# Slot selection moved into the dynamics product, and a reordered opening, in a dynamic depthwise 3x3 convolution

**Trace summary.** How to read it: one execution, slowest core, us unless ns; L and a number is a source line. 1 busy time by engine, 2 the same in 40 slices (tenths; PEclk the granted TensorE clock), 3 DMA queues, 4 the chain that set the end, 5 groups by cost and what they waited for, 6 DMA issues and landing times.

```text
span 270.7 us, 9000 instructions
## 1 busy us (share of the span) xinstructions
PE 237.2 (88%) x3506; PEld 183.5 (68%) x3506; DVE 236.0 (87%) x569; ACT 213.4 (79%) x386; POOL 227.5 (84%) x258
## 2 busy tenths in 40 slices
PE   0018997997999999999999999999999999999991
PEld 0014784785868686868677777868686877778670
DVE  2737789799999999999999999999999999755645
ACT  2116877698898989989898989898998989899520
POOL 0044266969999999999999999999999999999982
PEclk9999999799999999999999999999999999999999
DMA  7999901298498979799897979797979744444466
GB/s 262 336 404 426 402 30 68 110 338 372 170 353 324 353 296 367 282 357 351 292 399 261 385 278 381 298 362 290 372 277 374 319 177 178 176 178 174 179 274 251
DMA packets 10371, 77.64 MB, mean 287 GB/s; under 512 B 1265, under 2 KB 1496, under 8 KB 2648
## 3 DMA queue, kind: packets, MB, share of 16 engines
q1 hardware_dynamic: 10328, 77.06, 74.4%
HBM read 39.31 MB, written 37.75 MB: 285 GB/s over the span
## 4 chain that ended last, share of the span: by engine, by line
POOL 65%; issue 14%; PE 12%; DMA 4%; DVE 2%; SPq 1%; ACT 0%; POOLq 0%; DVEq 0%; ACTq 0%
POOL outs L841 46%; POOL inv_std L798 9%; PE conv_ps L426 7%; DMA gates<-gate 4%; PE conv_ps L432 2%; POOL tap L832 2%; POOL roots L824 1%; POOL avg L812 1%; POOL moments L808 1%; POOL square L806 1%; PE conv_ps L488 1%; POOL moments L803 1%; POOL numbers L822 1%; DVE outs L576 1%; SPq L314 1%
## 5 line engine op out<-in xcount | busy, mean ns | idle before, releaser
L426 PE MATMUL conv_ps<-xs,taps 64*64 64x448 f32 x1536 | 226.2, 555 | 2.5 <-DVE taps L550 1.5
L841 POOL TENSOR_TENSOR outs<-outs,linear 128x1152 f32<-128x1152 f32 x63 | 166.1, 2645 | 1.6 <-DVE outs L576 1.4
L432 PE MATMUL conv_ps<-xs,taps 64*64 64x128 f32 x1536 | 122.0, 273 | 0.0
L426 PEld LDWEIGHTS conv_ps<-xs,taps 64*64 64x64 f32 x1536 | 107.6, 134 | 20.3 <-issue 7.0
L576 DVE SCALAR_TENSOR_TENSOR outs<-xs,beta,conv_ps 128x576 f32<-128x576 f32 x128 | 102.6, 802 | 16.9 <-PE conv_ps L426 16.6
L713 ACT ACTIVATE linear<-xs,slope 128x576 f32<-128x576 f32 x128 | 109.4, 858 | 3.2 <-POOL outs L841 3.2
L432 PEld LDWEIGHTS conv_ps<-xs,taps 64*64 64x64 f32 x1536 | 102.1, 134 | 12.3 <-issue 6.1
L523 DVE BATCH_NORM_STATS2 pieces<-xs 128x6 f32<-128x64 f32 (+1 forms) x256 | 102.6, 451 | 5.1 <-DMA xs<-x 5.1
L688 ACT ACTIVATE xs<-xs,shift 128x594 f32<-128x594 f32 x128 | 99.4, 780 | 0.0
L798 POOL TENSOR_TENSOR inv_std<-numbers,minus_half 128x8 f32<-128x8 f32 x16 | 26.4, 1648 | 4.5 <-ACT dev_mean L694 4.5
L543 DVE TENSOR_TENSOR taps<-dyn_ps,tap 128x1512 f32<-128x1512 f32 (+1 forms) x19 | 27.9, 1481 | 2.1 <-POOL tap L832 2.1
(11 more groups left out here) (59 smaller groups left out, 153.7 us busy)
## 6 DMA issues: line engine op xcount, KB each, us to landing
xs<-x SPq DMA_DIRECT2D x30, 1188.0 KB, 11.0
out<-outs SPq DMA_DIRECT2D x30, 1152.0 KB, 5.2
xs<-x SPq DMA_DIRECT2D x4, 594.0 KB, 5.6
out<-outs SPq DMA_DIRECT2D x3, 576.0 KB, 2.9
out<-outs SPq DMA_DIRECT2D x2, 288.0 KB, 2.6
cst<-const SPq DMA_DIRECT2D x1, 248.0 KB, 7.0
w1s<-w1r SPq DMA_DIRECT2D x1, 115.9 KB
gates<-gate SPq DMA_DIRECT2D x1, 8.0 KB
```

The costliest lines, as they stand in the source:

```text
L426: return nc.tensor.matmul(tile(i, g, taken)[:, START:BANK], taps[given, i % 2, at:at + HALF], xs[given, i % XBUFS, g, 0:PAIRED, 1 + shift: ...
L432: return nc.tensor.matmul(tile(i, g, half)[:, BANK:END], taps[half, i % 2, at:at + HALF], xs[half, i % XBUFS, g, PAIRED:BLOCKS, 1 + shift: ...
L841: nc.gpsimd.tensor_tensor(tile, tile, linear[:, PAIR * k:PAIR * (k + 1)].rearrange("p g n -> p (g n)"), ALU.add).then_inc(out_ready, 1)
```

**Starting point.**

| | before |
|---|---|
| median of 3 runs | 272.12 us (271.8 to 272.37) |
| profiled execution | 272.44 us, span 270.7 us |
| PE busy | 237.2 us (88%) |
| DVE (VectorE) busy | 236.0 us (87%) |
| ACT (ScalarE) busy | 213.4 us (79%) |
| POOL (GpSimd) busy | 227.5 us (84%) |
| chain that ended last | POOL 65%, issue 14%, PE 12%, DMA 4% |
| mean granted TensorE clock | 0.992 |

**Reference program.**

```python
def _gn(v, G=32, eps=1e-05):            # one channel per group
    g = v.reshape(B_, G, C_ // G, H_, W_)
    m = jnp.mean(g, axis=(2, 3, 4), keepdims=True)
    s = jnp.var(g, axis=(2, 3, 4), keepdims=True)
    return ((g - m) / jnp.sqrt(s + eps)).reshape(v.shape)

def _L0_conv_ref(x, w1, b1, fscale, conv_bias):
    avg = x.mean(axis=(2, 3))
    dyn = avg @ w1.T + b1               # w1: (C*9, C)
    wk = jax.nn.sigmoid(dyn).reshape(b * c, 1, K, K)
    y = lax.conv_general_dilated(xf, wk, ..., padding=[(1, 1), (1, 1)], feature_group_count=b * c)
    y = y.reshape(b, c, h, w) + conv_bias[None, :, None, None]
    return (x - y) * fscale[None, :, None, None] * x + y

x = x + _L0_conv_ref(_gn(x), L0_conv_w1, L0_conv_b1, L0_conv_fscale, L0_conv_conv_bias)
```

**Patch.**

- The dynamics product had 4 columns for each tap, one for each slot, with additive rows of -1e30 for the three slots that are not the partition's own; after the sigmoid the reduction `own_taps` summed over slots and the constant centre. Now the averages are copied into `avg_rows` so that only the columns of the own slot are filled (stride 129, the rest zeroed once), and four accumulated products of 72 columns each, one for each slot, give the own taps directly. `own_taps` is gone; in `dynamics_first` and `dynamics_second` 4 matmuls of 288 columns become 16 of 72.
- The -1 of the centre tap goes into the band and the signs of the weights (`turn_weights` on ScalarE, once, which waits for the weights and stands ahead of the first image's negative mean): 1 - 2 near the centre times the sigmoid of the negated sum.
- In the opening `gates` is loaded ahead of the constants and the first image in 8 transfers rather than 4; the first image's counts, moments and average columns are on VectorE; more products that keep TensorE busy; the bn_stats of image 1 are put in two runs of four tiles around the first average columns.
- The places of the statistics chain in the orders of images 0, 1 and 2 differ; from image 3 on they are as before, but for `own_taps`.

```diff
-WARM = 240
-
-START_AHEAD, AHEAD = 4, 6
+WARM = 176
+
+AHEAD = 6
...
-FIRST_LOADS = 4
+FIRST_LOADS = 8
...
+    near = ((slot[:, None] == m % SLOTS) & (np.abs(row[:, None] - m // SLOTS) <= 1)).astype(np.float32)
+    band = np.stack([near, near, near], axis=1)
+    band[:, 1] -= 2 * ((slot[:, None] == m % SLOTS) & (row[:, None] == m // SLOTS))
...
+    giver_of = np.full(PARTS, TAPS)
+    giver_of[:TAPS * C] = np.arange(TAPS * C) // C
+    giver_of[TAPS * C:INPUTS] = np.arange(TAPS)
+    put("turn", 1.0 - 2.0 * (giver_of[:, None] == np.arange(TAPS)))
...
-        w1s = sb("w1s", [INPUTS, GROUPS * SETS * SLOTS])
+        w1s = sb("w1s", [PARTS, SLOTS, GROUPS * SETS])
...
-        avg_rows = sb("avg_rows", [INPUTS, PARTS])
-        sig = sb("sig", [PARTS, GROUPS * SETS, SLOTS + 1])
-        less_one = sb("less_one", [PARTS, GROUPS * SETS])
+        avg_rows = sb("avg_rows", [PARTS, SLOTS * (PARTS + 1)])
+        sig = sb("sig", [PARTS, GROUPS * SETS])
...
             load_first()
+            sp.dma_start(gates[:].rearrange("p a g -> p (a g)"), gate).then_inc(gates_loaded, 16)
             sp.dma_start(cst[:], const).then_inc(consts_loaded, 16)
-            sp.dma_start(w1s[:], w1r).then_inc(params_loaded, 16)
-            sp.dma_start(gates[:].rearrange("p a g -> p (a g)"), gate).then_inc(params_loaded, 16)
+            sp.dma_start(w1s[:].rearrange("p s t -> p (s t)"), w1r).then_inc(weights_loaded, 16)
...
+            def rows_of(rows, s, cols):
+                return avg_rows[rows, s * PARTS + cols.start:s * PARTS + cols.stop]
+
             def averages_whole(j):
+                pe.wait_ge(last_columns_set, 1)
                 pe.wait_ge(avg_cols_ready, j + 1)
                 nc.tensor.matmul(avg_ps, avg_cols[TOP], const_of("phase")[TOP],
                                  start=True, stop=True).then_inc(avg_rows_done, 1)
 
             def dynamics_whole(j):
                 pe.wait_ge(constants_set, 1)
+                pe.wait_ge(weights_turned, TAPS)
                 pe.wait_ge(avg_rows_ready, j + 1)
-                nc.tensor.matmul(dyn_ps[:, 0:GROUPS * SETS * SLOTS], avg_rows[:], w1s[:],
-                                 start=True, stop=True).then_inc(dyn_done, 1)
+                for s in range(SLOTS):
+                    ins = nc.tensor.matmul(sums_ps, rows_of(slice(0, INPUTS), s, slice(0, PARTS)), w1s[0:INPUTS, s],
+                                           start=s == 0, stop=s == SLOTS - 1)
+                ins.then_inc(dyn_done, 1)
...
             def dynamics_first(j):
                 at_least(pe, matrices_ready, matrix_steps(j))
                 pe.wait_ge(avg_rows_ready, j + 1)
-                for cols in (TOP, BOTTOM):
-                    nc.tensor.matmul(dyn_ps[cols, 0:GROUPS * SETS * SLOTS], avg_rows[TOP, cols], w1s[TOP],
-                                     start=True, stop=False).then_inc(dyn_half, 1)
+                for s in range(SLOTS):
+                    for cols in (TOP, BOTTOM):
+                        nc.tensor.matmul(sums_ps[cols], rows_of(TOP, s, cols), w1s[TOP, s],
+                                         start=s == 0, stop=False).then_inc(dyn_half, 1)
 
             def dynamics_second(j):
-                pe.wait_ge(dyn_half, 2 * j)
-                for cols in (TOP, BOTTOM):
-                    nc.tensor.matmul(dyn_ps[cols, 0:GROUPS * SETS * SLOTS], avg_rows[HALF:INPUTS, cols], w1s[HALF:INPUTS],
-                                     start=False, stop=True).then_inc(dyn_done, 1)
+                rest = slice(HALF, INPUTS)
+                pe.wait_ge(dyn_half, 2 * SLOTS * j)
+                for s in range(SLOTS):
+                    for cols in (TOP, BOTTOM):
+                        nc.tensor.matmul(sums_ps[cols], rows_of(rest, s, cols), w1s[rest, s],
+                                         start=False, stop=s == SLOTS - 1).then_inc(dyn_done, 1)
...
+            MEAN = {1: (0, 1), 2: (0, 14), 3: (1, 11)}
+            SPREAD = {1: (0, 3), 2: (1, 2), 3: (1, 15)}
+            AVERAGES = {1: (0, 9), 2: (1, 6), 3: (2, 4)}
+            DYNAMICS = {1: (0, 11), 2: (1, 8), 3: (2, 6)}
...
+            first = xs[:, 0, 0].rearrange("p k w -> p (k w)")
+            pe.wait_ge(first_loaded[0], 16)
+            for g in range(GROUPS + 1):
+                at_least(pe, pieces_done, g)
+                keep_warm(first[:, 0:PARTS], first[:, 0:WARM], 1)
+            pe.wait_ge(consts_loaded, 16)
+            still = (const_of("average"), cst[:, 0:WARM])
             mean_whole(0)
+            keep_warm(*still, 1)
             spread_whole(0)
-            keep_warm(3)
-            pe.wait_ge(last_columns_set, 1)
+            keep_warm(*still, 4)
+            pe.wait_ge(r_ready, 1)
+            keep_warm(*still, 1)
             averages_whole(0)
-            pe.wait_ge(params_loaded, 32)
+            keep_warm(*still, 1)
             dynamics_whole(0)
-            keep_warm(2)
-            mean_whole(1)
-            keep_warm(1)
+            keep_warm(*still, 2)
+            pe.wait_ge(sig_ready, 1)
+            keep_warm(*still, 1)
+            pe.wait_ge(tap_ready, 1)
+            keep_warm(*still, 1)
...
-            def own_taps(j):
-                dve.wait_ge(sig_ready, j + 1)
-                nc.vector.tensor_reduce(less_one[:], sig[:], AX_X, ALU.add).then_inc(less_one_ready, 1)
-
...
+            def first_count():
+                dve.wait_ge(pieces_done, GROUPS)
+                nc.vector.tensor_scalar(pieces[:, 0, :, 1], pieces[:, 0, :, 1], const_of("counts"), None,
+                                        ALU.mult).then_inc(counted_ready, 1)
+
+            def first_moments():
+                dve.wait_ge(rows_done, 1)
+                dve.wait_ge(neg_mean_ready, 1)
+                nc.vector.tensor_tensor(moments[:, 0], row_stats[:, 0, :, 0], neg_mean_of(0), ALU.add).then_inc(dev_ready, 1)
+                dve.wait_ge(dev_ready, 1)
+                nc.vector.tensor_tensor(square[:], moments[:, 0], moments[:, 0], ALU.mult).then_inc(square_ready, 1)
+                dve.wait_ge(square_ready, 1)
+                nc.vector.tensor_tensor(moments[:, 1], row_stats[:, 0, :, 1], square[:], ALU.add).then_inc(moments_ready, 1)
+
+            def first_averages():
+                dve.wait_ge(zstats_copied, 2)
+                dve.wait_ge(r_ready, 1)
+                nc.vector.tensor_tensor(avg[:], dev_mean[:], inv_std[:, 0], ALU.mult).then_inc(avg_ready, 1)
+                dve.wait_ge(avg_ready, 1)
+                nc.vector.tensor_tensor(avg_cols[:, 0:TAPS * C].rearrange("p (a g) -> p a g", g=GROUPS),
+                                        const_of("spread")[:, 0:TAPS * C].rearrange("p (a g) -> p a g", g=GROUPS),
+                                        avg[:].unsqueeze(1).to_broadcast([PARTS, TAPS * SLOTS, GROUPS]),
+                                        ALU.mult).then_inc(avg_cols_ready, 1)
...
             dve.wait_ge(consts_loaded, 16)
+            first_count()
+            rows(0)
             nc.vector.tensor_copy(band_ps, const_of("band")).then_inc(constants_set, 1)
-            rows(0)
             nc.vector.tensor_copy(avg_cols[:, TAPS * C:], const_of("spread")[:, TAPS * C:]).then_inc(last_columns_set, 1)
+            first_moments()
             dve.wait_ge(neg_f_ready, 1)
             nc.vector.reciprocal(inv_neg_f[:], neg_f).then_inc(inv_ready, 1)
-            nc.vector.tensor_copy(sig[:, :, SLOTS], const_of("centre")).then_inc(centres_filled, 1)
-            for g in range(GROUPS):
+            for g in range(4):
                 bn(1, g)
-            dve.wait_ge(centres_filled, 1)
-            own_taps(0)
+            first_averages()
+            for g in range(4, GROUPS):
+                bn(1, g)
+            dve.wait_ge(tap_ready, 1)
+            last_column(0)
+            first_matrices(0, 1)
             rows(1)
-            first_matrices()
-            for g in range(START_AHEAD):
+            first_matrices(1, PAIRS)
+            for g in range(3):
                 bn(2, g)
...
                 if i == 0:
-                    for g in range(START_AHEAD - 1):
-                        bn(2, START_AHEAD + g)
+                    for g in range(5):
                         product(0, g)
-                    bn(2, GROUPS - 1)
-                    product(0, 3)
+                        bn(2, 3 + g)
+                    product(0, 5)
                     rows(2)
-                    bn(3, 0)
-                    product(0, 4)
-                    own_taps(1)
-                    bn(3, 1)
-                    product(0, 5)
+                    matrices(1)
+                    for g in range(6, GROUPS):
+                        bn(3, g - 6)
+                        product(0, g)
                     bn(3, 2)
-                    matrices(1)
-                    product(0, 6)
                     bn(3, 3)
-                    product(0, 7)
-                    for g in range(4, AHEAD):
-                        bn(3, g)
+                elif i == 1:
```

(110 more changed lines are left out.)

104 lines of the change are left out of this document (44 added, 60 removed).

**Effect.** New time over old: 0.9838, so faster.

| | before | after |
|---|---|---|
| median | 272.12 us (271.71 to 272.69, 13 runs) | 268.96 us (266.17 to 271.72, 13 runs) |
| ratio | | 0.9838, 95% interval [0.9807, 0.9869] |
| profiled execution | 272.44 us, span 270.7 us | 269.07 us, span 267.2 us |

By the ratio the change makes the kernel 1.6% faster (4.4 us), by the two medians 1.2% (3.2 us): the ratio leaves out the four slowest executions of the kernel after (270.8 us and more, with a mean granted clock of 0.978 to 0.993 where the other nine have 0.994 to 0.997), the median doesn't. The scatter itself is news: 1.0 us before, 5.6 us after.

The account below looks back on a forecast made before the run. GpSimd was taken to bound the full pipeline, VectorE the stretch up to 65 us. Convolution about 4.2 us earlier (about 2.5 of the wait plus 1.7) gave 272.1 - 4.2 = 267.9 us, 8 in 10 between 264.0 and 271.0.

Parts of the forecast that it names:

- GpSimd bounds an image at 14.58 us and the slot mechanism doesn't change that: Full pipeline: waits stay on GpSimd, 14.58 us per image; the change takes nothing from GpSimd, so no gain from image 3.
- The gates' late landing costs the opening its wait of 5.64 us, and loading them earlier takes it away: Opening: gates came at 15.71 us, VectorE stood still 5.64 us up to 17.76; now the gates come early.
- The weights, now the last small load, are through near 16 us and hold the negative mean, so only 2.5 us of the wait go: Opening, ScalarE: turning the weights precedes image 0's negative mean, through near 16 us; about 2.5 us of the wait goes.
- The vanished reduction, the smaller sigmoid and the chain on VectorE let convolution begin 1.7 us earlier: Opening: these three, with the reduction's idle of 1.64 us, give another 1.7 us; convolution should begin near 24.5 us.
- The reduction lies in time that VectorE has to spare, so from image 3 on nothing is gained: From image 3: VectorE loses a 0.53 us reduction per image, GpSimd nothing, so no gain expected.
- The head start lasts, since VectorE's work behind it is nearly the same: Convolution start to 65 us: VectorE limits, two reductions less (-1 us), image 0's small operations more (+1 us); 4.2 us stays.
- The 12 more weight loads make TensorE the limit: Every image: 16 small matmuls for 4 might cost 0.4 us in each of 15 images, ending near 274 us; slower: 0.07.

**Why the prediction was right in its time and wrong in its reasons.**

The forecast was 267.9 us, between 264.0 and 271.0, and faster; measured were 268.96 us and a ratio of 0.9838. The main cause of the gain is one that the forecast did not name. The weights were loaded as 103 rows before and as 128 after. Padding the 103 rows with zeros to 128, in the kernel before and with nothing else changed, brought 272.2 to 267.5 us, 4.7 us. The main cause that the gain is not larger is the new order of images 0 to 2: with the old order put back in the kernel after, it took 264.4 us.

The whole comes out as a sum of four runs, each with one thing more. By their ratios to the kernel before, in us (by the medians in brackets): the weights padded -4.5 (-4.7); the slot mechanism with it -2.4 (-2.1); the new opening with it -0.9 (-1.0), which is within the noise; the new order of images 0 to 2 with it +3.4 (+4.6). The sum is -4.4 (-3.2).

GpSimd scales the next image's factors once in every image; the time from one such scaling to the next is called what the image costs.

- **GpSimd bounds an image at 14.58 us and the slot mechanism doesn't change that.** Right for the cost of an image: the scalings are 14.6 us apart from image 3 or 4 on in the kernel before, in the kernel after and with the slot mechanism alone (14.58, 14.56, 14.57 us).
- **The gates' late landing costs the opening its wait of 5.64 us, and loading them earlier takes it away.** The wait was read rightly and its cause wrongly; this is the step that failed, though the sum didn't show it. The gates were late because the 103 rows of weights lay ahead of them. With the gates loaded first in the kernel before, they were used at 9.66 us for 15.71, but VectorE then waited 5.73 us for image 1, and the time fell by 1.4 us only (ratio 0.9948, median 270.4 us). With the gates put last in the kernel after, the time did not rise (267.6 us).
- **The weights, now the last small load, are through near 16 us and hold the negative mean, so only 2.5 us of the wait go.** Wrong: they were there at 11.29 us. The estimate had carried the slow load of before over to a load that no longer was slow. Convolution began at 23.11 us and not at 24.5, 5.6 us earlier and not 4.2 (in the profiled execution; in the other kernels with this opening it began between 20.5 and 23.6 us).
- **The vanished reduction, the smaller sigmoid and the chain on VectorE let convolution begin 1.7 us earlier.** The gain is there, its place is another. With the slot mechanism added to the padded weights convolution began at 24.61 us for 24.04, later and not earlier, and in the kernel after at 23.11. The 2.4 us that the mechanism brought came in images 0 to 2 (17.01, 15.02 and 15.29 us for 18.32, 16.70 and 14.59). With the weights padded alone GpSimd had waited 3.32 us in image 0 for the reduction ahead of its scaling of image 1's taps; without the reduction it waited 1.81 us for the sigmoid, and that scaling started 0.85 us earlier. GpSimd's timeline in the two, and what is left open behind it:

```profile
37.70 0.31 POOL L833 TENSOR_TENSOR tap<-less_one,roots 128x72 f32<-128x72 f32 x1 [3.32 <-DVE less_one L536]
```

```profile
36.85 0.31 POOL L844 TENSOR_TENSOR tap<-sig,roots 128x72 f32<-128x72 f32 x1 [1.81 <-ACT sig L706]
```

  The padded kernel also has a stretch of lower clock (0.57 from 42 to 46 us) that the kernel with the slot mechanism doesn't have (1.00 from 28 to 66 us). How much of the 2.4 us is the reduction's and how much the clock's, no run separates.

- **The reduction lies in time that VectorE has to spare, so from image 3 on nothing is gained.** Right for the place where the kernel before had it: added again there, two products ahead of the matrices, it left an image of the kernel after at 14.55 us. VectorE's time is not simply free, though: the same reduction of 0.52 us right ahead of the matrices took 14.88 us per image and 273.5 us in all.
- **The head start lasts, since VectorE's work behind it is nearly the same.** Wrong in mechanism: the order counted and not the sum. GpSimd reached image 1 7.1 us earlier than before and image 2 only 4.0 us earlier. It stood still 4.97 us for the mean of image 3, which came late from TensorE, VectorE and ScalarE; TensorE had waited 1.37 us for image 2's average columns. With image 3's chain alone in the new order image 1 took 17.7 us and GpSimd waited 2.95 us, with image 2's alone 16.1 and 1.33 us, with neither 14.8 and nothing, with both 19.7 and 4.97 us. The forecast gain of 4.2 us was 2.5 and 1.7 with nothing lost; the measured one was 7.8 less 3.4. That they come near each other is luck.
- **The 12 more weight loads make TensorE the limit.** Not so: 14.57 us per image with them.

What stays open: which of the places in image 3's chain does the harm. Moving one addition of GpSimd ahead of the wait shortened image 1 from 19.73 to 17.35 us, but 1.3 us of the gain were left two images later, and the time (268.5 us) did not tell.

**What to carry to other kernels.**

Look at the row count of every load, small ones too: 103 rows of weights held all that lay behind them in the queue, 99 and 128 rows did not, and the wait was then put down to the load behind. When a change has several parts, run each alone before believing a net gain: here the parts were worth -7.8 us and +3.4. In a pipeline of engines with fixed orders a head start is only kept if no queue has a wait for a later image ahead of work that is ready. Of two places for the same 0.5 us of work, try the one that doesn't lengthen the longest stretch without the operation that the others wait for.

**What the runs showed of the hardware.**

- **A load of 103 rows.** With these 115.9 KB in the queue the DMA engines moved 277 GB/s between 8 and 10 us, for 415 with 128 rows, and the issue of the next load took 3.98 us for 0.47. In the kernel after, with 99 rows, they moved 401 GB/s in that stretch, and the eight issues behind the weights took 3.75 us together.
- **TensorE's speed in the opening.** The mean time of one 448-column product, in the groups by line, before from 28 to 32 us, before from 48 to 50 us, and then after from 28 to 32 us:

```profile
L426 PE MATMUL conv_ps<-xs,taps 64*64 64x448 f32 x10 | 4.3, 974 | 0.0
```

```profile
L426 PE MATMUL conv_ps<-xs,taps 64*64 64x448 f32 x11 | 3.4, 960 | 0.0
```

```profile
L432 PE MATMUL conv_ps<-xs,taps 64*64 64x448 f32 x35 | 4.9, 546 | 0.0
```

It is slow in two stretches before. In the second the granted clock (the third column from the right) falls with it, after a stretch in which TensorE was busy for only 0.51 of 2 us. The windows of before:

```profile
44.00:46.00 2.00, 0.51 (x6) 0.00 (x0) 2.00 (x4) 1.99 (x3) 1.92 (x3) 1.00 0.00 0
...
48.00:50.00 2.00, 2.00 (x21) 1.27 (x18) 0.53 (x1) 2.00 (x5) 2.00 (x2) 0.50 0.56 230
```

A clock of 0.50 is the lower of the two levels, 1.2 GHz, and 1.00 the upper, 2.4 GHz; the 0.66 from 46 to 51 us is a mean of both. In the windows of the first slow stretch the record says 1.00 although a product takes as long as at 0.50, so there the duration has to be read and not the clock column. That the clock was low there too is inferred from the duration.

After, with idle products from 3.7 us on, all profiled kernels with the new opening had products of 0.54 to 0.55 us from 28 us on. The moment at which TensorE became fast for good lay between about 12 and 26 us. The six of them whose idle products took 0.32 us from 20 to 22 us began convolution between 20.5 and 22.0 us, and the four with 0.51 to 0.53 us between 22.6 and 23.6 us; the kernel after is one of the four. That is likely part of the new scatter of 5.6 us: in the kernel with the old orders, 4 more idle products brought the range from 3.9 us to 1.6, of six executions each.

What such a stretch costs before can be read from the executions that ran beside the experiments. Those with a mean granted clock of 0.996 took 270.3 to 270.8 us, all others, with 0.988 to 0.992, took 271.5 to 272.9 us: about 1.7 us. No trace shows which stretch differed between them.
